# A two-sided adjacency product: the first panel in two column halves, and a reordered start

### What does this kernel compute?

```
h0 = maximum(layernorm(x), 0)
e  = par[0] * par[1] * (diag[:, None] * h0 @ W) + h0     # users and items apart
h  = adj @ (adj.T @ e)
out = x + layernorm(h) * gamma + beta + h0
```

### Which lines change?

Panel 0 is loaded as two halves of 256 columns, each in ten "quads" of four tiles, and `work[:, 0]` is seen as `halves` for this panel alone. Each half has its own v sums (even tiles in partitions 0 to 63, odd ones in 64 to 127; `center` becomes 128x64 and folds the two), its own flip, and its own moves. The wide sums of the first half are interleaved with the v sums of the second. `turn(0, ...)` now comes entirely after the last chunk of e. The product diag times par goes from VectorE to GpSimd; the first copy of the wide sums from VectorE to ScalarE; ScalarE's operations on the five chunks are in another order; the v sums of panel 1 wait for centred e chunk by chunk; in panel 1 VectorE turns v after 12 pairs instead of 16. TensorE starts with two 128x512 products of zeros. A load of panel 2 waits for the narrow sums of panel 0, whose tiles now lie elsewhere.

```diff
+    TAKE_FIRST = 12
+    AHEAD = 6
+    QUADS = T // 4
+    QUADS_AHEAD = 3
...
             def load_first(u):
-                sp.dma_start(work[:, 0, 2 * u:2 * u + 2, :],
-                             tiles_of(adj_users, adj_items, 2 * u, 2)[:, :, 0:W]).then_inc(first_in[u], 16)
+                s, q = u // QUADS, u % QUADS
+                sp.dma_start(halves[:, s, 4 * q:4 * q + 4, :],
+                             tiles_of(adj_users, adj_items, 4 * q, 4)[:, :, W // 2 * s:W // 2 * s + W // 2]
+                             ).then_inc(first_in[u], 16)
...
+                        if p == 2 and LOAD * k == WIDE:
+                            sp.wait_ge(narrow_done, 1)
...
+            act.wait_ge(wide_done, 1)
+            act.wait_ge(xr_ready, CHUNKS)
+            for g in range(G):
+                nc.scalar.copy(h_acc[:, 0:WIDE, g, :], h_sum[g][:].rearrange("p (t r) -> p t r", r=SQ)).then_inc(wide_taken, 1)
...
             var(3)
-            turn(0, 0, 1)
+            var(4)
             inverse(3)
             take_product(3)
-            var(4)
-            turn(0, 1, 4)
             inverse(4)
             take_product(4)
-            turn(0, 4, PAIRS)
+            turn(0, 0, PAIRS)
             for c in range(CHUNKS):
                 center_e(c)
-            dve.wait_ge(xr_ready, CHUNKS)
-            take_wide(0)
             for p in range(1, PANELS - 1):
                 if p == 1:
-                    turn(p, 0, TAKE_AT)
+                    turn(p, 0, TAKE_FIRST)
+                    turn_v(p)
+                    turn(p, TAKE_FIRST, WIDE)
+                    take_narrow(0)
+                    turn(p, WIDE, PAIRS)
...
+            pe.wait_ge(warm_ready, 1)
+            for _ in range(2):
+                nc.tensor.matmul(spare[0][:], warm[:, 0:P], warm, start=True, stop=True)
...
+            def add_quads(s, first, end):
+                for q in range(first, end):
+                    pe.wait_ge(first_in[QUADS * s + q], 16)
+                    for t in range(4 * q, 4 * q + 4):
+                        part = D * (t % 2)
+                        last = nc.tensor.matmul(v_sum[s][part:part + D, 0:W // 2], e[:, t, :], halves[:, s, t, :],
+                                                start=t < 2, stop=t >= T - 2)
+                    last.then_inc(pair_added, 1)
...
+            def first_wide(half, rounds):
+                pe.wait_ge(pair_turned, QUADS * half + WIDE // 2)
+                for n in rounds:
+                    s, jb = (0, 2, 1, 3)[n // 2], JB // 2 * half + n % 2
+                    pe.wait_ge(v_moved, G * half + n // 2 + 1)
+                    for g in range(G):
+                        last = wide_sums(0, g, G * jb + (g - s) % G, half == 0 and n == 0, half == 1 and n == HALF - 1)
+                return last
...
-            flip_first_v()
-            first_wide_step()
+            flip_first_v(0)
+            add_quads(1, 0, QUADS_AHEAD)
+            first_wide(0, range(AHEAD))
+            add_quads(1, QUADS_AHEAD, QUADS)
+            first_wide(0, range(AHEAD, HALF - 1))
+            flip_first_v(1)
+            first_wide(0, range(HALF - 1, HALF))
+            first_wide(1, range(HALF)).then_inc(wide_done, 1)
             add_pairs(1, 0, PAIRS, PAIRS)
```

More of the change, by code:

```diff
@@ L69, in build @@
         ident = sb("ident", [P, P])
-        center = sb("center", [P, P])
+        center = sb("center", [P, D])
         fold = sb("fold", [P, 2, D])
@@ L87, in build @@
         hv = h_acc[:].rearrange("p t g r -> p (t g r)")[:, 0:T * D].rearrange("p (t d) -> p t d", d=D)
+        halves = work[:, 0].rearrange("p t w -> p (t w)").rearrange("p (s t w) -> p s t w", s=2, w=W // 2)
         ones = h_acc[:].rearrange("p t g r -> p (t g r)")[:, T * D:T * D + P]
         turned = v_rep[:, 0].rearrange("p j d -> p (j d)").rearrange("p (b k r) -> p b k r", b=2, k=4)
+        warm = v_rep[:, 1].rearrange("p j d -> p (j d)")[:, 0:512]
         fin_square = work[:, 0, 0:TAIL + 1, :]
@@ L113, in build @@
         ones_ready = sem("ones_ready")
+        warm_ready = sem("warm_ready")
         par_spread = sem("par_spread")
@@ L120, in build @@
         norm_in = sem("norm_in")
-        first_in = [sem(f"first_in{u}") for u in range(PAIRS)]
+        first_in = [sem(f"first_in{u}") for u in range(2 * QUADS)]
         adj_in = [[sem(f"adj_in{b}_{k}") for k in range(GROUPS)] for b in range(2)]
@@ L236, in _ @@
                 load_x(c)
-            for u in range(PAIRS):
+            for u in range(2 * QUADS):
                 load_first(u)
@@ L265, in _ @@
             nc.gpsimd.memset(fold[:, 0, :], 0.0)
-            nc.gpsimd.memset(center[:], 0.0).then_inc(pool_step, 1)
+            nc.gpsimd.memset(center[:], -1.0 / D).then_inc(pool_step, 1)
             pool.wait_ge(pool_step, 1)
@@ L271, in _ @@
                                     fill=1.0, base=0, pattern=[[-1, D]], channel_multiplier=1)
-            nc.gpsimd.memset(center[0:D, 0:D], -1.0 / D).then_inc(pool_step, 1)
+            nc.gpsimd.affine_select(out=center[:], in_=center[:], compare_op=ALU.not_equal, fill=1.0 - 1.0 / D, base=0,
+                                    pattern=[[-1, D]], channel_multiplier=1).then_inc(pool_step, 1)
             pool.wait_ge(pool_step, 2)
-            nc.gpsimd.memset(center[D:P, D:P], -1.0 / D).then_inc(pool_step, 1)
-            pool.wait_ge(pool_step, 3)
             nc.gpsimd.affine_select(out=fold[:, 0, :], in_=fold[:, 0, :], compare_op=ALU.not_equal,
                                     fill=1.0, base=-D, pattern=[[-1, D]], channel_multiplier=1)
-            nc.gpsimd.affine_select(out=center[:], in_=center[:], compare_op=ALU.not_equal, fill=1.0 - 1.0 / D, base=0,
-                                    pattern=[[-1, P]], channel_multiplier=1).then_inc(pool_step, 1)
+            nc.gpsimd.affine_select(out=center[:], in_=center[:], compare_op=ALU.not_equal, fill=1.0 - 1.0 / D, base=-D,
+                                    pattern=[[-1, D]], channel_multiplier=1).then_inc(pool_step, 1)
+            pool.wait_ge(par_ready, 1)
+            pool.wait_ge(diag_in, 2 * 16)
+            for kind, part in ((0, slice(0, TU)), (1, slice(TU, T))):
+                nc.gpsimd.tensor_scalar(diag[:, part], diag[:, part], par[:, kind, 0:1], par[:, kind, 1:2],
+                                        ALU.mult, ALU.mult).then_inc(gain_ready, 1)
             def scale_h(c):
@@ L306, in _ @@
                 residual(c)
-            pool.wait_ge(pool_step, 4)
+            pool.wait_ge(pool_step, 3)
             nc.gpsimd.tensor_tensor(fold[:, 1, :], fold[:, 0, :], gamma[:], ALU.mult).then_inc(gamma_ready, 1)
@@ L363, in _ @@
             nc.scalar.copy(w_two[D:P, 0, D:P], w_two[0:D, 0, 0:D]).then_inc(w_copied, 1)
[L364 to L389, removed]
+            take_turned(0)
@@ new lines, in _ @@
+            square(1)
+            act.wait_ge(par_spread, 1)
+            nc.scalar.copy(par[:].rearrange("p k n -> p (k n)"), spare[1][:, 0:4]).then_inc(par_ready, 1)
+            root(0)
+            take_turned(1)
+            clip(0)
+            act.wait_ge(w_i_in, 16)
+            nc.scalar.copy(w_two[D:P, 1, D:P], w_two[0:D, 1, 0:D]).then_inc(w_copied, 1)
+            square(2)
+            take_turned(2)
+            root(1)
+            clip(1)
+            square(3)
+            root(2)
@@ new lines, in _, with take_first_v, moved @@
+            take_turned(3)
+            clip(2)
+            square(4)
+            root(3)
+            clip(3)
+            take_turned(4)
+            root(4)
+            clip(4)
+            def take_first_v(half):
+                act.wait_ge(pair_added, QUADS * half + QUADS)
+                at_least(act, v_flipped, half)
+                nc.scalar.copy(v_t[:].rearrange("p j c -> p (j c)"), v_sum[half][:, 0:W // 2]).then_inc(v_taken, 1)
+            def moved(rows, half, s):
+                first = JB * s + JB // 2 * half
+                return v_rep[rows, 0, first:first + JB // 2]
@@ L390, in move_first_v @@
+            def move_first_v(half):
+                act.wait_ge(v_flipped, half + 1)
+                blocks = spare[half][:, 0:JB // 2 * D].rearrange("q (k d) -> q k d", d=D)
+                nc.scalar.copy(moved(slice(0, P), half, 0), blocks).then_inc(v_moved, 1)
+                nc.scalar.copy(moved(slice(P // 2, P), half, 2), blocks[0:P // 2])
+                nc.scalar.copy(moved(slice(0, P // 2), half, 2), blocks[P // 2:P]).then_inc(v_moved, 1)
                 for s in (1, 3):
@@ L392, in move_first_v @@
                         g = (q + s) % G
-                        last = nc.scalar.copy(moved(slice(SQ * g, SQ * g + SQ), s), blocks[SQ * q:SQ * q + SQ])
+                        last = nc.scalar.copy(moved(slice(SQ * g, SQ * g + SQ), half, s), blocks[SQ * q:SQ * q + SQ])
                     last.then_inc(v_moved, 1)
@@ L418, in repeat_v @@
                 last.then_inc(v_ready, 1)
-            take_first_v()
-            move_first_v()
+            for half in range(2):
```

(63 more changed lines are left out.)

### Where does the old version spend its time?

The page is one execution under the profiler, slowest core; times in us unless marked ns, Lnnn a source line. Parts: engine busy times, 40 slices in busy tenths (PEclk is TensorE's granted clock), DMA queues, the critical chain, the costliest instruction groups (busy, mean ns, idle before and its releaser), DMA issues.

```text
span 380.8 us, 12512 instructions
## 1 busy us (share of the span) xinstructions
PE 365.7 (96%) x5794; PEld 219.2 (58%) x5794; DVE 287.0 (75%) x341; ACT 65.5 (17%) x161; POOL 54.9 (14%) x86
## 2 busy tenths in 40 slices
PE   4997999999999999999999999999999999999993
PEld 3664456664565466446645654664566456456982
DVE  5999979994699099629936990996399369849756
ACT  4610300220040005001300500050023005001121
POOL 4755800100010001001000100010010001001055
PEclk9999999999999999999999999999999999999998
DMA  8999999929895898779598958987795979920012
GB/s 270 391 385 380 386 386 387 386 63 342 296 393 195 324 341 322 256 277 391 195 372 287 388 186 315 356 307 265 278 391 193 387 277 387 386 99 2 5 45 97
DMA packets 55747, 108.39 MB, mean 285 GB/s; under 512 B 2544, under 2 KB 3824, under 8 KB 55696
## 3 DMA queue, kind: packets, MB, share of 16 engines
q1 hardware_dynamic: 54832, 107.22, 78.1%
q10 hardware_dynamic: 736, 0.32, 0.3%
q0 software_dynamic: 128, 0.07, 0.1%
HBM read 106.29 MB, written 1.31 MB: 283 GB/s over the span
## 4 chain that ended last, share of the span: by engine, by line
PE 92%; DVE 6%; DMA 1%; ACT 0%; issue 0%; DVEq 0%
PE rest_sum L709 43%; PE h_sum L740 33%; PE rest_sum L758 7%; DVE work L493 4%; PE h_sum L758 2%; PE rest_sum L792 2%; PE h_sum L792 2%; PE h_sum L686 2%; DMA xr<-x_dram 1%; PE rest_sum L803 0%; PE rest_sum L675 0%; DVE xr L657 0%; DVE h_acc L462 0%; DVE stat L460 0%; DVE fin L611 0%
## 5 line engine op out<-in xcount | busy, mean ns | idle before, releaser
L493 DVE STREAM_TRANSPOSE work<-work 128x1024 f32<-128x1024 f32 x200 | 227.5, 1205 | 66.8 <-PE rest_sum L709 66.8
L709 PE MATMUL rest_sum<-work,e 128*64 128x256 f32 x1600 | 176.9, 380 | 1.0 <-DMA work<-adj_dram 1.0
L709 PEld LDWEIGHTS rest_sum<-work,e 128*64 128x64 f32 x1600 | 113.3, 137 | 66.1 <-issue 8.8
L740 PE MATMUL h_sum<-work,v_rep 32*64 32x512 f32 x2304 | 125.6, 588 | 0.8 <-DVE work L493 0.8
L740 PEld LDWEIGHTS h_sum<-work,v_rep 32*64 32x64 f32 x2304 | 51.5, 132 | 69.3 <-issue 67.5
L412 ACT COPY v_rep<-v_t 32x256 f32<-32x256 f32 x68 | 27.4, 403 | 231.2 <-DVE v_t L507 198.9
L320 POOL COPY v_rep<-v_t 32x256 f32<-32x256 f32 x36 | 14.4, 399 | 291.7 <-DVE v_t L507 262.7
L758 PE MATMUL rest_sum<-work,v_rep 32*64 32x256 f32 x896 | 26.0, 378 | 0.0
L758 PEld LDWEIGHTS rest_sum<-work,v_rep 32*64 32x64 f32 x896 | 20.0, 131 | 5.5 <-DVE work L493 2.7
L417 ACT COPY v_rep<-v_t 32x256 f32<-32x256 f32 x36 | 14.5, 403 | 0.5
L532 DVE TENSOR_TENSOR h_acc<-rest_sum,h_acc 128x256 f32<-128x256 f32 x28 | 9.7, 404 | 0.0
(11 more groups left out here) (89 smaller groups left out, 135.9 us busy)
## 6 DMA issues: line engine op xcount, KB each, us to landing
work<-adj_dram SPq DMA_DIRECT2D x90, 1024.0 KB, 12.0
work<-adj_dram SPq DMA_DIRECT2D x20, 512.0 KB, 11.7
xr<-x_dram SPq DMA_DIRECT2D x5, 256.0 KB, 4.6
out_dram<-xr SPq DMA_DIRECT2D x8, 128.0 KB, 1.9
out_dram<-xr ACTq DMA_DIRECT2D x2, 128.0 KB, 1.8
gamma<-L_gnn_ln_gamma_dram POOLq DMA_DIRECT2D x1, 32.0 KB, 5.4
beta<-L_gnn_ln_beta_dram POOLq DMA_DIRECT2D x1, 32.0 KB, 5.5
w_two<-L_gnn_W_u_dram ACTq DMA_DIRECT2D x1, 16.0 KB, 3.7
```

The lines of the kernel that those rows point to most:

```text
L493: nc.vector.transpose(pair, pair).then_inc(pair_turned, 1)
L709: last = nc.tensor.matmul(part[D * h:D * h + D], e[:, t, :], work[:, p % 2, t, W // 2 * h:W // 2 * h + W // 2], start=t in (0, 2 * split), ...
L740: last = nc.tensor.matmul(h_sum[g][D * h:D * h + D, 0:WIDE * SQ].rearrange("d (b t r) -> d b t r", b=2, r=SQ), block_of(p, g, j), wide_row ...
```

### How fast was the old version?

| | |
|---|---|
| time, median of 3 | 383.48 us |
| profiled execution, its own time | 382.58 us |
| profiled execution, span | 380.8 us |
| TensorE (PE) busy | 365.7 us, 96% |
| VectorE (DVE) busy | 287.0 us, 75% |
| ScalarE (ACT), GpSimd (POOL) busy | 65.5 us, 54.9 us |
| mean of HBM traffic | 283 GB/s |
| granted clock of TensorE | 0.997 |

### Faster or slower?

New time over old: 0.9969, so close to no change.

The changed kernel takes 382.05 us, the median of 7 runs (381.72 to 382.88), against 383.55 us before (7 runs, 382.65 to 383.93). The ratio of the means is 0.9969, with a 95% interval of 0.9957 to 0.9981: faster by about 1.2 us (0.31% of 383.55), between 0.7 and 1.6; the medians differ by 1.5 us. Single executions of one kernel scatter by about 1.2 us, as much as the gain. So a step of a few tenths in one trace is read as that execution's, and the verdict on a cause rests on the ratios.

The account below looks back on a forecast made before the run. The prediction took TensorE alone to bound the kernel from 38.41 us, VectorE before. Panel 1 some 2.2 us earlier, less 0.3 us for VectorE, gave 383.5 - 1.9 = 381.6 us, range 379.6 to 383.3 us.

Parts of the forecast that it names:

- the start of panel 1 sets the gain: TensorE alone is the chain from 38.41 us; the change pays what it moves panel 1's start ahead of 52.41 us.
- VectorE at its transposes at about 20 us: VectorE, panel 0: four transposes leave the making of e; with the diag step, transposes begin about 20 instead of 24.82 us.
- Wide sums from about 29 us: TensorE, panel 0: the first half needs only eight transposes, so its wide sums can start at about 29 us.
- About 21 us from there to panel 1: TensorE without a wait: 14 us of wide sums, seven quads of v at about 0.9 us, one flip.
- the forecast 2.2 us at panel 1: TensorE: panel 1 starts at about 50.2 us instead of 52.41, some 2.2 us earlier.
- Full rate with rows of 1 KB: Load of panel 0: the sum takes nothing off for rows of 1 KB instead of 2 KB.
- the way to a slower kernel: First panel's load at some 270 GB/s, panel 1 loaded near 74 us, v about 5 us late: 388 us; slower 0.12.
- VectorE takes 0.3 us back: Panel 1: VectorE's transposes and narrow copy end near 78.5 us, TensorE wants the turned panel at 78.3; 0.3 us off.
- The products of zeros: TensorE's start: they only speed TensorE where VectorE sets the pace; no gain of their own in the sum.

### Why the direction was right and the gain smaller than forecast

**The main cause is shown.** The forecast was 1.9 us less, 381.6 us; the kernel became faster by about 1.2 us (382.05 us from 383.55, ratio 0.9969, 0.9957 to 0.9981) because TensorE multiplies the first half of panel 0 while the second half is still loading. With everything of the change but the two halves the kernel took 383.48 us against 383.14 before (ratio 1.0007, 0.9996 to 1.0018). With the halves kept but all of the second half's v added ahead of the first wide product it took 385.95 us (1.0074, 1.0054 to 1.0093). So neither the rest of the change without the halves, nor the halves without the interleaving, brings anything; the filled wait does. Whether the interleaving would gain as much without the earlier e was not run.

**That the start of panel 1 sets the gain: right.** The prediction said that TensorE runs without a gap from the wide sums of panel 0 on, so that only an earlier start on panel 1 pays. In the two traces that start moved from 52.41 to 51.44 us, and the span ended 0.6 us earlier. With all of the second half's v ahead of the wide sums it moved to 56.09 us, and the span grew to 385.1 us from 380.8.

**VectorE at its transposes at about 20 us: right.** They began at 19.66 us.

**Wide sums from about 29 us: late by half a us in that execution.** They began at 29.54 us. The eighth transpose was done near 28.7 us as forecast, but TensorE had stood 0.67 us before the load of the third quad. The prediction took this start from VectorE alone and left the load out. In the kernel before, the load was nearly as late as VectorE: with the whole panel and an earlier e it let the wide sums begin only at 38.30 us, against 38.41. With two quads ahead instead of three the wide sums began at 28.91 us, released by VectorE, but TensorE then came to the last 144 of them 0.3 us later, as the third quad still had to be added, and the kernel took 382.49 us (ratio 0.9979, 0.9968 to 0.9990): to add the third quad first was no loss.

**About 21 us from there to panel 1: the mis-sized term.** It measured 51.44 - 29.54 = 21.9 us. The 256 wide products took 15.10 us instead of the 14 us put in; 8.73 us of that is the last 144 of them. The same 144 took 8.74 us in the kernel with all of the second half's v ahead, and 7.91 us both in the one without the products of zeros and in the one with two quads ahead, so 0.8 us of the forecast gain went here in the trace. Each kernel has one trace; whether it belongs to the kernel or to the execution, and what sets it off, stays open. Together with the late start, the forecast 2.2 us at panel 1 became 0.97 us in the trace. (The terms 29 and 21 us add up to 50.0 us, where the prediction has 50.2.)

**Full rate with rows of 1 KB: wrong, but it cost little.** The sum left the rate of the load as it was and kept a fall only as the way to a slower kernel, at some 270 GB/s. It fell by a tenth: 349 GB/s from 10 to 20 us, against 389 in the kernel that loads the whole panel in rows of 2 KB. Where nothing covers the load, the last quad comes 4.0 us later (39.48 against 35.48 us). The interleaving covers nearly all of that, since TensorE has the first half's wide sums to do; what showed ahead of panel 1 was the 0.67 us at the third quad.

**VectorE takes 0.3 us back: right in place, 0.19 us in size.** It turned v of panel 1 only at 68.9 us, and its last transposes held the narrow products until 79.74 us, 28.30 us after the start of panel 1 where before it was 28.11. With panel 0 loaded whole and the rest of the change kept it was 28.30 us too (80.59 - 52.29), and 28.31 us with panel 1 at 56.09 us (84.40 - 56.09): the new order of VectorE costs 0.19 us whenever panel 1 starts, and does not eat a larger gain. In the kernel with two quads ahead and panel 1 at 50.85 us it was a load of panel 2 that held TensorE, for 0.34 us at 77.65 us.

**The products of zeros: called a matter of no weight.** Without them the kernel took 382.06 us (ratio 0.9963, 0.9951 to 0.9976), the gain of the full change. In the traces eight early instructions took 2.05 us without them and 1.14 us with them, and e came later; that leaving them out costs nothing at all is not shown.

### What carries over to other kernels?

When an engine waits for a whole first tile to load, cut the tile so that the second product can start on one part, and place it ahead of the first product on the next part: the order, one constant here, decided it, since the halves without it cost 0.7%. Before counting on the cut, price the shorter rows that it makes of each load. And ask what stands right behind the new start: when TensorE came to panel 1 half a us earlier still, a wait for the next load took most of that back within 30 us.

### What did the runs show of the hardware that was not expected?

- The row length of a load still matters between 1 and 2 KB: 128-partition loads of `adj` with rows of 2 KB moved 389 GB/s, with rows of 1 KB 349 GB/s, and the 16 engines were no less busy (share 1.06 and 1.10 in the same stretch).
- The last 144 wide products of panel 0, of 32x64 weights, took 7.91, 7.91, 8.73 and 8.74 us in four kernels (in the chain of waits, or from its starts; a timeline prints 0.07 us more), with the same granted clock of 1.00 printed. The weight loads of the slow case, from its timeline, show where it happens:

```profile
48.27 0.17 PEld L786 LDWEIGHTS h_sum<-work,v_rep 32*64 32x64 f32 x7 [0.25 <-issue]
48.69 0.17 PEld L786 LDWEIGHTS h_sum<-work,v_rep 32*64 32x64 f32 x6 [0.26 <-issue]
49.50 0.23 PEld L786 LDWEIGHTS h_sum<-work,v_rep 32*64 32x64 f32 x16 [0.64 <-issue]
49.99 0.14 PEld L786 LDWEIGHTS h_sum<-work,v_rep 32*64 32x64 f32 x2 [0.25 <-issue]
50.42 0.13 PEld L786 LDWEIGHTS h_sum<-work,v_rep 32*64 32x64 f32 x1 [0.30 <-issue]
```

Groups of eight go out every 0.43 us up to here; then groups come short, one gap of 0.64 us falls in, and the last slots hold two instructions and one. No wait on another engine is named for it.

- Eight equal instructions took 2.05 us early in one kernel (2.06 us in the kernel before) and 1.14 us in another whose TensorE had multiplied zeros before. The profile prints a granted clock of 1.00, the upper level of 2.4 GHz, for that stretch of both, so that column does not account for the difference; what does is not shown.
